# Macaron block (ternary FFN, minGRU layer, ternary FFN): the order of the work at the start and between FFN 1 and the recurrent layer

## What was changed

At the start each of the first four groups gets a link of its own (groups 0 and 1 had one each, 2 and 3 shared one); the later ones stay pairs. GpSimd makes the constants of the gram products first of all. VectorE takes the comparison of the ternary weights apart in two, one ahead of the first reciprocal, and does the low half of group 0 ahead of the second reciprocal; it does one block of statistics fewer ahead of the loop, so each later one comes a step later. At the turn the gates of group 0 and the transpose of the recurrent layer's group 1 are put ahead of the gram products and down projection of group 15, and the sums of squares follow on ScalarE; in the recurrent steps the scan comes ahead of `finish_ffn`.

```diff
--- before.py
+++ after.py
@@ -128,7 +128,7 @@
 
 
         def links(l):
-            return {0: [(l, 0, 1), (l, 1, 1)] + [(l, g, 2) for g in range(2, groups, 2)],
+            return {0: [(l, g, 1) for g in range(4)] + [(l, g, 2) for g in range(4, groups, 2)],
                     1: [(l, g, 1) for g in range(groups)],
                     2: [(l, g, 2) for g in range(0, groups, 2)]}[l]
 
@@ -224,10 +224,10 @@
                     pool.wait_ge(scan_done, g - 1)
                 eng.tensor_tensor(inject[:, g % 2, :], sig_i[:, g % 2, :], cand[:, g % 2, :], ALU.mult).then_inc(inject_done, 1)
 
+            gram_constants()
             ln_roots(0, *links(0)[0])
             norm(0)
             ln_roots(1, *links(0)[1])
-            gram_constants()
             norm(1)
             ln_roots(2, *links(0)[2])
             for s in range(0, 3 * groups):
@@ -238,6 +238,8 @@
                     inject_step(r)
                 if 0 <= s - 12 < groups:
                     rnn_scales(s - 12)
+                if k == 0:
+                    ln_roots(3, *links(0)[3])
                 if k + 4 < groups and k % 2 == 1:
                     ln_roots(link_of(0, k + 3), *links(0)[link_of(0, k + 3)])
                 if 0 <= s - 28 < groups and s % 2 == 0:
@@ -321,12 +323,13 @@
                     eng.copy(down_w[:], Y[:, 1]).then_inc(w_taken, 1)
                 ffn(k, k + 1)
             act.preload_act_table(ACT.Sigmoid)
-            sum_squares(groups - 1)
             for r in range(groups):
                 for n in range(3):
                     gate(r, n)
                 if r + 1 < groups:
                     turned(groups + r + 1)
+                if r == 0:
+                    sum_squares(groups - 1)
             act.preload_act_table(ACT.Gelu)
             turned(2 * groups)
             for k in range(groups):
@@ -447,13 +450,14 @@
                 up(k, 1)
                 gram(k - 1)
                 down(k - 1)
-            gram(groups - 1)
-            down(groups - 1)
             for r in range(groups):
                 gates(r)
                 if r >= 1:
                     turn_back(r - 1)
                 turn(groups + r + 1)
+                if r == 0:
+                    gram(groups - 1)
+                    down(groups - 1)
             up(groups, 0)
             turn(2 * groups + 1)
             up(groups, 1)
@@ -486,10 +490,12 @@
                 m.then_inc(limit_done, 1)
                 dve.wait_ge(limit_done, 1)
 
-            def ternary(n, raw, out):
+            def ternary_below(n, raw):
                 if n:
                     dve.wait_ge(ternary_done, n)
                 vec.tensor_scalar(below[:], raw, limit[:, 2 * n + 1:2 * n + 2], None, ALU.is_lt).then_inc(below_done, 1)
+
+            def ternary(n, raw, out):
                 dve.wait_ge(below_done, n + 1)
                 vec.scalar_tensor_tensor(out=out[:], in0=raw, scalar=limit[:, 2 * n:2 * n + 1], in1=below[:],
                                          op0=ALU.is_gt, op1=ALU.subtract).then_inc(ternary_done, 1)
@@ -579,32 +585,32 @@
             mean_var(0, 0)
             weight_sum(0)
             weight_sum(1)
-            stats(0, 1)
             weight_limits()
+            ternary_below(0, up_raw[:].rearrange("p c d -> p (c d)"))
             scales(0, *links(0)[0])
             ternary(0, up_raw[:].rearrange("p c d -> p (c d)"), up_t)
+            stats(0, 1)
             mean_var(0, 1)
-            scales(1, *links(0)[1])
             stats(0, 2)
             mean_var(0, 2)
+            low_part(0)
+            scales(1, *links(0)[1])
+            ternary_below(1, down_raw[:])
+            ternary(1, down_raw[:], down_t)
             stats(0, 3)
             mean_var(0, 3)
-            low_part(0)
-            ternary(1, down_raw[:], down_t)
             scales(2, *links(0)[2])
-            stats(0, 4)
-            mean_var(0, 4)
             for s in range(0, 3 * groups + 2):
                 k, r, q = s, s - groups, s - 2 * groups
                 F = k if k < groups else groups + q
                 in_ffn = 0 <= k < groups or 0 <= q < groups
-                if k + 5 < groups:
-                    stats(0, k + 5)
-                    mean_var(0, k + 5)
+                if k + 4 < groups:
+                    stats(0, k + 4)
+                    mean_var(0, k + 4)
+                if 0 <= r - 1 < groups:
+                    scan(r - 1)
                 if not in_ffn:
                     finish_ffn(k, q)
-                if 0 <= r - 1 < groups:
-                    scan(r - 1)
                 if 0 <= r < groups:
                     candidate(r)
                 if 0 <= r - 2 < groups:
@@ -626,6 +632,8 @@
                     add_rnn(r - 1)
                 if r == groups - 1:
                     low_part(groups)
+                if k == 0:
+                    scales(3, *links(0)[3])
                 if k + 4 < groups and k % 2 == 1:
                     scales(link_of(0, k + 3), *links(0)[link_of(0, k + 3)])
                 if 0 <= s - 28 < groups and s % 2 == 0:
```

## The program it belongs to

```python
def _ternary_linear(x, w):
    alpha = jnp.mean(jnp.abs(w))
    w_q = jnp.sign(w) * (jnp.abs(w) > 0.5 * alpha)
    rms = jnp.sqrt(jnp.sum(x * x, axis=-1, keepdims=True)) / jnp.sqrt(d)
    return jnp.einsum('bsd,fd->bsf', x / (rms + EPS), w_q)
def ffn(x):                     # w_up 512x128, w_down 128x512
    return _ternary_linear(gelu(_ternary_linear(x, w_up)), w_down)
def attn(x):                    # f = sigmoid(x Wf), i = sigmoid(x Wi)
    # h_t = f_t h_(t-1) + i_t g(x_t Wh), h_0 = 0.5, computed in logs
    ...
x = x + 0.5 * ffn(_layernorm(x))
x = x + attn(_layernorm(x))
x = x + 0.5 * ffn(_layernorm(x))
```

## Where the time went without the edit

| | before |
|---|---|
| median of the runs | 316.09 us (315.79 to 317.27) |
| profiled execution: its own time | 318.31 us |
| its span | 316.6 us |
| busy PE, DVE, ACT, POOL | 85%, 80%, 69%, 72% |
| mean granted clock of TensorE | 0.96 |

### One profiled run, no edit

One profiled execution on the slowest core, in us unless ns is written; L12 is line 12 of the kernel. 1 busy time (PEld: TensorE's weight loads), 2 busy tenths in 40 slices (PEclk: granted clock), 3 DMA queues, 4 the chain that ended last, 5 costly groups with the idle time before them and its releaser, 6 DMA issues.

```text
span 316.6 us, 7663 instructions
## 1 busy us (share of the span) xinstructions
PE 270.1 (85%) x2701; PEld 196.2 (62%) x2701; DVE 254.1 (80%) x795; ACT 217.1 (69%) x486; POOL 229.4 (72%) x418
## 2 busy tenths in 40 slices
PE   0366999999999998598888885967999999999983
PEld 0233887887788787254444442434878878878863
DVE  4458699999989995578999985389687887887873
ACT  1254798998998995335555452358889989989971
POOL 3897367977979774769999999694769779776131
PEclk9995999999999999959999998697999999999999
DMA  5960000000000000000000000000011111121122
GB/s 168 296 158 0 3 3 0 2 3 2 2 3 1 2 3 2 0 0 1 0 3 1 0 1 0 0 2 1 16 54 36 46 56 35 47 58 36 41 61 66
DMA packets 18037, 9.59 MB, mean 30 GB/s; under 512 B 592, under 2 KB 17872, under 8 KB 18000
## 3 DMA queue, kind: packets, MB, share of 16 engines
q1 hardware_dynamic: 16896, 8.39, 9.7%
q10 hardware_dynamic: 1104, 0.72, 0.8%
HBM read 4.92 MB, written 4.19 MB: 29 GB/s over the span
## 4 chain that ended last, share of the span: by engine, by line
PE 52%; DVE 19%; POOL 14%; ACT 7%; issue 5%; DMA 1%; POOLq 0%; DVEq 0%; ACTq 0%
PE Y L404 13%; PE U L369 8%; PE U L370 7%; PE G L391 7%; PE G L392 7%; POOL root L184 6%; DVE st L505 5%; PE T L351 4%; DVE hidden L564 4%; PE U L419 4%; POOL xn L207 3%; DVE mv L511 2%; ACT h_hi L275 2%; DVE cand L554 2%; PE G L386 2%
## 5 line engine op out<-in xcount | busy, mean ns | idle before, releaser
L207 POOL TENSOR_SCALAR xn<-X,neg_mean,rstd 128x128 f32<-128x128 f32 x192 | 84.1, 452 | 3.6 <-DVE rstd L518 0.7
L269 ACT ACTIVATE U<-U 128x1024 f32<-128x1024 f32 x64 | 65.5, 1024 | 30.9 <-PE U L370 30.6
L526 DVE SCALAR_TENSOR_TENSOR h_lo<-U,h_hi 128x1024 f16<-128x1024 f32 x64 | 77.9, 1217 | 2.0 <-ACT h_hi L275 1.9
L214 POOL TENSOR_TENSOR rms<-ssq,half 128x4 f32<-128x4 f32 x32 | 32.9, 1028 | 51.0 <-ACT square_junk L301 50.9
L275 ACT ACTIVATE h_hi<-U 128x1024 f16<-128x1024 f32 x64 | 65.9, 1030 | 1.0
L369 PE MATMUL U<-xt_hi,up_w 128*128 128x512 f16 x128 | 51.3, 400 | 12.9 <-DVE h_lo L526 7.0
L391 PE MATMUL G<-h_half,h_hi 128*128 128x128 f16 x512 | 61.1, 220 | 0.0
L392 PE MATMUL G<-h_lo,h_hi 128*128 128x128 f16 x512 | 61.0, 220 | 0.0
L404 PE MATMUL Y<-down_w,h_hi 128*128 128x128 f16 x512 | 60.6, 219 | 0.0
L404 PE MATMUL Y<-down_w,h_lo 128*128 128x128 f16 x512 | 60.6, 219 | 0.0
L392 PEld LDWEIGHTS G<-h_lo,h_hi 128*128 128x128 f16 x512 | 50.3, 98 | 3.9 <-issue 0.3
(11 more groups left out here) (69 smaller groups left out, 381.4 us busy)
## 6 DMA issues: line engine op xcount, KB each, us to landing
X<-in_L_attn_x SPq DMA_DIRECT2D x16, 256.0 KB, 5.3
out_x<-X SPq DMA_DIRECT2D x16, 256.0 KB, 2.3
up_raw<-in_L_ffn_w_up ACTq DMA_DIRECT2D x1, 256.0 KB, 4.2
down_raw<-in_L_ffn_w_down ACTq DMA_DIRECT2D x1, 256.0 KB, 5.0
gate_raw<-in_L_attn_Wh ACTq DMA_DIRECT2D x1, 64.0 KB, 4.6
gate_raw<-in_L_attn_Wi ACTq DMA_DIRECT2D x1, 64.0 KB, 4.3
gate_raw<-in_L_attn_Wf ACTq DMA_DIRECT2D x1, 64.0 KB, 4.3
```

Of the source, the lines that this page charges most:

```text
L207: m = eng.tensor_scalar(xn[:, n % 2, t, :], X[:, c, :], neg_mean[l][:, c:c + 1], rstd[l][:, c:c + 1], ALU.add, ALU.mult)
L269: eng.activation(U[part][:], U[part][:], ACT.Gelu, scale=1.0 / XN_SPLIT).then_inc(gelu_done, 1)
L526: vec.scalar_tensor_tensor(out=h_lo[:, F % 2, 2 * part:2 * part + 2, :], in0=U[part][:], scalar=H_SPLIT, in1=h_hi[:, F % 2, 2 * part:2 * p ...
```

## Timing with the edit

New time over old: 0.9716, so faster.

| | before | after |
|---|---|---|
| median of four runs | 315.94 us | 307.32 us (305.90 to 308.48) |
| profiled execution: its own time | 318.31 us | 305.90 us |
| its span | 316.6 us | 304.2 us |
| mean granted clock of TensorE | 0.96 | 0.989 |

The ratio is 0.9716 (95% interval 0.9656 to 0.9776): the medians lie 8.6 us apart, and the forecast was 309.5 us. The two profiled executions lie further apart than the medians, 12.4 us, because that of before was one of its longer ones (318.31 against a median of 315.94) and that of after one of its shorter ones: its four runs are two near 306.1 us and two near 308.4, and the median lies between the pairs.

The account below looks back on a forecast made before the run. It took the fill and the passage to the recurrent layer to differ, with FFN 1 between them at VectorE's and TensorE's pace. Sum: 316.1 - 3.3 (start, net) - 3.3 (turn) = 309.5 us, range 306.5 to 312.8.

Parts of the forecast that it names:

- The start: Fill before the first FFN step: second up projection near 22.2 us instead of 26.32, a gain of 4.1 us.
- The statistics pushed into the loop: FFN 1's loop: one statistics block, about 1.2 us on a nearly full VectorE, moves in; 0.8 us taken back.
- the forecast's net for the start: Fill before the first FFN step: 4.1 us gained, 0.8 taken back for the statistics block, net 3.3 us.
- The turn: Passage from FFN 1 to recurrent layer: y_scale at 128.5 instead of 131.76, third gate of group 1 at 129.8; gain 3.3 us.
- The fear that the first gates, between two waits, would run at the lower clock: At the turn: longer lower clock, plus VectorE stalls in FFN 1's loop, would end near 318.5 us; chance of slower 0.02.
- I count nothing: Behind TensorE's idle stretch at the turn: the low granted clock may shorten a little; no gain was counted.

## Review

### Why the prediction was right, and which term was too small

The cause of the outcome is the new order at both places, which takes about 6.7 us off the path, and with it less time of TensorE at its lower clock, which is worth some 2 us more. The 6.7 us are the distance of two traces at the transpose of the recurrent group 3 (136.41 against 129.67 us), one of the old order with its two waits of TensorE largely filled with matmuls that nobody reads, one of the new order with its wait at the start filled likewise; in both the clock was high at both places. The kernel went from 315.94 to 307.32 us, a ratio of 0.9716 (0.9656 to 0.9776). The forecast was 309.5 us, in a range of 306.5 to 312.8.

**The start.** The forecast said that the second up projection starts at 22.2 us instead of 26.32, because a root on GpSimd has half the columns and the low half of group 0's transposed rows no longer stands behind the second reciprocal in VectorE's order. It starts at 22.50, 3.8 us earlier where 4.1 were forecast. With the pair of groups 2 and 3 back in one link the root took 2.91 us instead of 1.65, that start moved to 23.64, and the kernel took 310.14 us; the other 2.7 us on the 26.32 of before come from the rest of the new order.

**The statistics pushed into the loop.** One block of statistics moves from the start into the loop, for which the forecast gave 0.8 us back, as VectorE is all but full in FFN 1. The lead of the trace of after over that of before (how much earlier the same transpose starts) fell from 6.5 us at group 3 to 6.0 at the end of FFN 1, so 0.5 us was lost. With 3.8 this makes 3.3 us, the forecast's net for the start; the two traces with filled waits are 3.3 us apart at the end of FFN 1. That the block is the cause is not shown: with the new order of the start alone, which moves it too, the lead went from 5.2 only to 5.1 us. That the net came out exactly is partly luck, as 4.1 and 0.8 were both 0.3 us too large.

**The turn.** The forecast put the gates of the recurrent group 0 ahead of FFN 1's last gram and down projection, followed the chain from there (injection, GpSimd's root, y_scale, FFN 1's last addition, the third gate of group 1), and gave it 3.3 us. y_scale of the last group came at 122.53 instead of 131.76 us; less the 6.0 us brought along this is 3.2 us, and the new order of the turn alone moved the third gate by 3.2 us too. The head of the chain is another than before: the root waits 0.29 us for the sums of squares behind the gram, and no longer stands behind the injection. The move of the gates does it: with the scan back behind the addition the kernel took 307.28 us, the same, and in the trace one transpose came 0.3 us later. The fear that the first gates, between two waits, would run at the lower clock did not come true: the six took 2.81 us, against 2.79 before.

**The term that missed: the lower clock, of which the forecast said "I count nothing".** It saw the low granted clock behind the wait at the turn and left it out, and did not count that behind the wait at the start at all. In the trace of before the granted clock was 0.50 and 0.53 behind these two waits of 4.15 and 2.38 us, and the gates of group 2 took 4.95 us; after, with waits of 2.22 and 0.41 us, it was 1.00, and the same gates took 2.84 us. In the two traces this is 2.7 us at the start and 3.0 at the turn, 2.6 of them in these gates. That it is a cause was shown with the order untouched: with matmuls that nobody reads put into the two waits, the kernel before went from 315.85 to 314.58 us, a ratio of 0.9938 (0.9903 to 0.9973), so 2.0 us (0.9 to 3.1), and its gates took 2.84 us. The remainder of the measured gain over the order's 6.7 us is 8.6 - 6.7 = 1.9 us and agrees with it, though the interval of the whole ratio is itself 1.9 us to either side. What a wait costs in clock changes from execution to execution: with the old order at the turn and the same wait of 2.38 us, but the new start, the gates of group 2 took 2.84 us. At a third place, the passage from the recurrent layer to FFN 2, whose order is as before, the clock falls before and after, and two traces that agreed within 0.1 us ahead of it were 1.0 us apart behind it.

The Trainium skill says in "TensorE: Matmul & The Clock Gate", Part 1, that the array's clock is throttled by default and activity releases it, and that the cold start of one and the same kernel varies from run to run. The traces agree: with the waits largely filled by work that serves nothing, the matmuls behind them ran at the higher level, and one order of the start had its second up projection at 0.38 us a matmul in one execution and, up to the rise, at 0.59 to 0.63 in another.

**Why the profiles overstate it.** Eighteen runs of before fall into groups by their mean granted clock: 318.0 to 318.5 us at 0.960, 315.3 to 316.0 near 0.971, and one of 315.11 at 0.978; of seven others, three took 317.2 to 317.3 us at 0.966. Those of after took 308.4 to 308.5 us at 0.978 and 305.9 to 306.2 near 0.989. At the same mean clock, 0.978, before and after are 6.7 us apart (315.11 and 308.4), which would be the order's share. Only one run of before had that clock, and the mean clock does not fix the time: with the start alone two runs took 313.0 and 313.5 us at 0.964 and 0.965, and three 314.4 to 314.7 at 0.970 to 0.971. So this proves nothing by itself. The profile of before was from its slowest group and that of after from its fastest, hence 12.4 us between the traces against 8.6 us between the medians. How often each group occurs was not measured well enough to forecast it.

The new start alone and the new turn alone were each worth 4.5 us by the ratio (0.9857 and 0.9859), where the forecast had 3.3 each; that fits this term missing once at each place. But the intervals (0.9813 to 0.9901 and 0.9804 to 0.9914) hold 3.3 us too, and the medians give 3.7 and 3.3 us, so these two runs don't size the term.

### What to carry to other kernels

A wait of TensorE has a second price behind it: when the granted clock falls, the matmuls that follow take longer (six gates took 4.95 us instead of 2.84), so read the durations and the clock of the stretch behind a wait and add what they lose to the value of shortening it. At the seam of two stages, look for work of the next stage that needs only what is ready, and put it ahead of the last work of the stage before, so that the small chained steps on other engines run under it. Look at the clock at every seam: the one ahead of FFN 2 was left as it was here, and TensorE ran at the lower clock there in every trace. When the time of a kernel falls into groups by its clock, check which group the profiled execution belongs to before taking a gain from it.

### What the runs showed of the hardware

GpSimd's power function (the roots) is costly by column: 1.02 us for 4 columns, 1.65 us for 8 and 2.91 us for 16, in each case on 128 partitions. One root of 16 columns therefore delays its first user by 1.26 us more than the first of two roots of 8 does.

The granted clock in the rows is not reliable ahead of the first change of level. In this stretch of the kernel with groups 2 and 3 back in one link it reads 1.00, while the seven matmuls of 128x512 f16 of the up projection that start in it take 0.63 us each, where later ones take 0.38 us:

```profile
24.00:28.00 4.00, 4.00 (x13) 1.00 0.00 0
```

At the start of a kernel the durations of a known matmul tell the level, not that column. A mean over the span that includes such a stretch reads too high as well: this trace has 0.983, and so has that of the whole change with its wait filled, whose second up projection ran at the higher level.
